# Expert loop: turn of inner two tiles and down product four tiles behind gate and up, with rings of four banks and buffers

## The chip, the core and the metric

The kernel runs on one core of a Trainium2 chip. Times are microseconds of device time for one execution, the median over the runs shown.

## The reference

Four sequences of 512 tokens with 512 features go through one block: a layer norm with modulation from `c`, a linear attention with rotary positions and residual, a second modulated norm, and a mixture of experts. The change lies in the experts alone. Cut to that:

```python
logits = x @ gate_w.T                          # 2048 tokens, 64 experts
topv, topi = top_k(logits, 8)
W = zeros(N, E).at[rows, topi].set(softmax(topv))
gu = einsum('nh,eih->nei', x, gu_w)            # H = 512, gate and up of 128 each
inter = silu(gu[..., :128]) * gu[..., 128:] * W[:, :, None]
out = einsum('nei,ehi->nh', inter, dp_w)       # back to 512
out = out + sigmoid(x @ sh_gate1_w.T) * shared_expert(x)
```

All data are float32. The kernel computes an expert only for the tokens that chose it.

## The kernel before, in words

**Stages.** Attention, norms, scores and the shared expert for four batches come first. The eight picks of each token are sorted by expert through a table in DRAM (L586). From some 378 us on the expert loop runs, and after it the eight results of each token are read back and summed (`late_row`, `late_pair`) and the output is written.

**Tiles.** A tile is 128 pairs of token and expert, all of one expert. With the reference's routing each expert has two or three tiles, 158 in all; they run in 20 rounds of eight (`ROUND`), so 160 with two empty ones. A round is written out; the rounds after the first are a loop over a register, with up to 23 passes of which those past the last used one are skipped.

**One tile t.** GpSimd gathers its 128 rows of x (`gather`, L624). TensorE turns them in four blocks (`turn`, L1678), ScalarE copies the result to SBUF (`take_x`, L820). Eight matmul instructions make gate and up, 128 columns each, in one PSUM bank (`gate_up`, L1683). ScalarE takes silu of the gate (`silu`, L826), VectorE multiplies it with up and the routing weight (`gated`, L1307). TensorE turns this inner tile (`turn_inter`, L1698), VectorE copies it (`take_inter`, L1321), TensorE multiplies it with the down weights (`down`, L1691, two instructions), VectorE copies the product (`take_y`, L1315), and GpSimd scatters its rows to DRAM (`put_rows`, L634).

**Order.** Every engine's order is written out by hand. In step t TensorE issues turn(t+2), gate_up(t), turn_inter(t-1), down(t-2). VectorE issues the row numbers for a gather seven tiles ahead (`tokens`, L1198), take_inter(t-1), gated(t), take_y(t-2). ScalarE issues take_x(t+2), `own_pairs` of t (routing weight and row numbers for the scatter, L835 and L836) and silu(t). GpSimd issues the gather of a later tile and put_rows(t). Semaphores count tiles. Two banks or buffers each hold gate and up (banks 2, 3), the turned inner tile (6, 7), the product (4, 5), and the SBUF tiles `act`, `inter` and `iT`; there are four buffers for y, eight for gathered rows and for row numbers.

**Weights.** SP loads the 768 KB of an expert into one of four slots (`load_w`, L483). `next_w` for expert e waits until the last down product of expert e-4 is done (the wait ends in the nop of L373) and until the load before has landed. For the last loads, from expert 61 on, SP also issues reads of finished rows: after each load, `read_early` waits for all scatters up to expert 57 (later 58) to land (`all_landed`, L526) and issues eight reads of 256 KB (L532). Further reads (`read_back`, L535) follow.

```python
for e in range(EXPERTS - 3, EV):
    next_w(e)
    n = e - (EXPERTS - 3)
    read_early(n // 2, range(TILES // 2 * (n % 2), TILES // 2 * (n % 2 + 1)))
```

**End.** After the loop TensorE has turn_inter of the last tile and two down products left, VectorE one take_inter and two take_y. Then VectorE adds five late pairs (L1363, L1364), on which the second part of the reads waits.

Of the kernel before, what the change touches and what calls it, by code (L numbers as in the profile page):

```python
# [27 lines left out]
P = 128  # L28
BATCH = 4
SEQ = 512  # L30
D = 512
# [21 lines left out]
YBUFS = 4  # L53
ROUNDS = EXPERT_TILES // ROUND
# [35 lines left out]
def build(nc, x_in, w_in, b_col, b_row, w_out, b_out, gates, experts, c_t, w_mod, tables, rope_rows,  # L90
# [8 lines left out]
    with ctx:  # L99
# [106 lines left out]
        act, inter, iT = ([region[5][:, (2 * j + i) * P:(2 * j + i + 1) * P] for i in range(2)] for j in range(3))  # L206
# [26 lines left out]


# [345 lines left out]
        def _(pool):  # L580
# [77 lines left out]
            def round_pool(r):  # L658
                for s in range(ROUND):
                    for n in ([AHEAD, AHEAD + 1] if s == 0 else [s + AHEAD + 1] if s + 1 < ROUND else []):  # L660
                        pool.wait_ge(s_gid, r * ROUND + n + 1)
                        gather(r * ROUND + n, n % ROUND)
                    put_rows(r * ROUND + s, s)
# [3 lines left out]
            with pool.Fori(1, ROUNDS) as r:  # L667
                with pool.If(r < used):
                    round_pool(r)
            for n in range(AHEAD):  # L670
# [9 lines left out]
        def _(sc):  # L680
# [141 lines left out]
            def silu(t, s):  # L822
                sc.wait_ge(s_G, t + 1)
                if not (isinstance(t, int) and t < 2):
                    sc.wait_ge(s_in, t - 1)
                sc.activation(act[s % 2], bank[2 + s % 2][:, 0:INNER], ACT.Silu).then_inc(s_sl, 1)  # L826
# [11 lines left out]
            def round_act(r):  # L838
                for s in range(ROUND):
                    take_x(r * ROUND + s + 2, s + 2)  # L840
# [21 lines left out]
        def _(ve):  # L862
# [438 lines left out]
            def gated(t, s):  # L1301
# [3 lines left out]
                if not (isinstance(t, int) and t < 2):  # L1305
                    ve.wait_ge(s_I, t - 1)
                ve.scalar_tensor_tensor(out=inter[s % 2], in0=bank[2 + s % 2][:, INNER:GU],  # L1307
                                        scalar=wgt[:, s:s + 1], in1=act[s % 2],
# [8 lines left out]
            def take_inter(t, s):  # L1317
                ve.wait_ge(s_I, t + 1)
                if not (isinstance(t, int) and t < 2):
                    ve.wait_ge(s_d, t - 1)  # L1320
                ve.tensor_copy(iT[s % 2], bank[6 + s % 2][:, 0:P]).then_inc(s_iT, 1)  # L1321
# [13 lines left out]
            def round_ve(r):  # L1335
                for s in range(ROUND):
# [5 lines left out]
                    if not (isinstance(t, int) and t < 1):  # L1342
                        take_inter(t - 1, (s - 1) % 2)
                    gated(t, s)
                    if not (isinstance(t, int) and t < 2):
                        take_y(t - 2, r if s >= 2 else r - 1, (s - 2) % ROUND)
# [6 lines left out]
            take_inter(used * ROUND - 1, ROUND - 1)  # L1353
            take_y(used * ROUND - 2, used - 1, ROUND - 2)
            take_y(used * ROUND - 1, used - 1, ROUND - 1)
# [35 lines left out]
        def _(pe):  # L1391
# [289 lines left out]
            def gate_up(t, s, w):  # L1681
                for k in range(KC):
                    mm = pe.matmul(bank[2 + s % 2][:, 0:GU], xT[s % 4][:, k, :], wqkv[:, bass.ds(w + k * GU, GU)],  # L1683
# [3 lines left out]
            def down(t, s, w):  # L1687
# [3 lines left out]
                pe.matmul(bank[4 + s % 2][:, :], iT[s % 2], wqkv[:, bass.ds(w + KC * GU, D)],  # L1691
                          start=True, stop=True).then_inc(s_d, 1)

            def turn_inter(t, s):
                pe.wait_ge(s_in, t + 1)
                if not (isinstance(t, int) and t < 2):
                    pe.wait_ge(s_iT, t - 1)
                pe.transpose(bank[6 + s % 2][:, 0:P], inter[s % 2], ident).then_inc(s_I, 1)  # L1698

            kept = [pe.alloc_register(n) for n in ("pe_last_but_one_at", "pe_last_at", "pe_next_at", "pe_next_loads")]  # L1700
# [6 lines left out]
            def round_pe(r):  # L1707
# [3 lines left out]
                if again:  # L1711
                    for i in range(3):
                        w[i - 2] = pe.snap(kept[i], min_val=0, max_val=(WSLOTS - 1) * WROW)
                    loaded[0] = pe.snap(kept[3], min_val=16, max_val=16 * EXPERTS)
                else:
                    w[0], loaded[0] = expert_of(r * ROUND)
                for s in range(ROUND):
                    t = r * ROUND + s
                    turn(t + 2, r + (s + 2) // ROUND, (s + 2) % ROUND)
                    pe.wait_ge(s_w, loaded[s])  # L1720
                    pe.wait_ge(s_xT, t + 1)
                    if not again and s == 0:
                        pe.wait_ge(s_sht, TPB * (HELD + 1))
                    gate_up(t, s, w[s])
                    w[s + 1], loaded[s + 1] = expert_of(t + 1)
                    if not again and s == 1:
                        pe.wait_ge(s_sht, TILES)
                    if again or t >= 1:
                        turn_inter(t - 1, (s - 1) % 2)
# [92 lines left out]
```

## Time and profile before

| | us |
|---|---|
| runs | 969.83, 966.76, 970.96 |
| median | 969.83 |
| profiled execution, its own time | 968.06 |
| its span, first to last instruction | 966.1 |
| mean granted TensorE clock | 0.973 |

The profiled execution is one more run. Busy time of an engine is given with its share of the span. Engines are PE (TensorE), PEld (its weight loads), DVE (VectorE), ACT (ScalarE), POOL (GpSimd) and SP, which only issues transfers. L12 is a line of the kernel before.

### The profile page before, as it was taken

How to read it: one execution, taken by the hardware profiler on the slowest of the kernel's cores; microseconds unless marked ns; L12 is line 12 of the kernel's file. 1: busy time of each engine (PE TensorE's matmuls, PEld its weight loads, DVE VectorE, ACT ScalarE, POOL GpSimd, SP SyncE). 2: the span in 40 equal slices, each digit the busy share in tenths (PEclk: the TensorE clock that was granted, in tenths of full speed). 3: DMA queues.
4: the chain of work that ended last, by engine and by line, in shares of the span. 5: the costliest groups of instructions: out<-in, count | busy, mean ns of one | idle time of the engine just before them, and what ended most of it. 6: DMA issues, size and time to landing. Idle time of an engine off the chain costs nothing.

```text
span 966.1 us, 18609 instructions
## 1 busy us (share of the span) xinstructions
PE 902.5 (93%) x3569; PEld 560.6 (58%) x3570; DVE 553.5 (57%) x1465; ACT 271.1 (28%) x789; POOL 478.2 (49%) x468
## 2 busy tenths in 40 slices
PE   6979999999999796899999999999999999998697
PEld 2424544354453443577777777777777777775243
DVE  3685776678768743344444444444444444444988
ACT  2021313123211301233333333333333333332000
POOL 0000025506516677666666657666657666666400
PEclk9988999999999699999999999999999999999799
DMA  9924003011202133577676778777768767898897
GB/s 340 330 78 153 0 1 103 1 44 36 69 0 61 56 118 119 175 247 244 228 244 220 273 248 273 279 237 241 238 233 278 244 242 235 279 403 325 330 419 305
DMA packets 68518, 192.06 MB, mean 199 GB/s; under 512 B 19926, under 2 KB 20438, under 8 KB 68104
## 3 DMA queue, kind: packets, MB, share of 16 engines
q1 hardware_dynamic: 38232, 120.28, 34.8%
q0 software_dynamic: 30256, 71.43, 22.4%
q8 instruction: 12, 0.20, 0.1%
q14 instruction: 18, 0.15, 0.0%
HBM read 158.98 MB, written 52.54 MB: 219 GB/s over the span
## 4 chain that ended last, share of the span: by engine, by line
PE 64%; DMA 9%; POOL 6%; DVE 5%; issue 5%; SPq 1%; DVEq 1%; ACT 0%; POOLq 0%
PE bank L1683 25%; PE bank L1691 13%; PE bank L1455 7%; PE bank L1678 6%; POOL slot_table L586 5%; PE bank L1502 5%; DMA wqkv<-in_experts 3%; PE bank L1752 3%; PE bank L1466 2%; PE bank L1698 2%; DMA front<-y_rows 1%; DMA wqkv<-y_rows 1%; DMA front<-h_rows,gid 1%; DMA slot_table<-pair,place 1%; PE bank L1566 1%
## 5 line engine op out<-in xcount | busy, mean ns | idle before, releaser
L1683 PE MATMUL bank<-wqkv,h2T 128*128 x1280 | 303.1, 380 | 0.3 <-DMA wqkv<-in_experts 0.3
L586 POOL DMA_INDIRECT slot_table<-pair,place x128 | 129.2, 1010 | 248.9 <-DVE place L1034 186.8
L1683 PEld LDWEIGHTS bank<-wqkv,h2T 128*128 128x128 f32 x1280 | 230.7, 190 | 25.4 <-issue 0.6
L634 POOL DMA_INDIRECT y_rows<-front,sid x160 | 165.1, 1032 | 119.1 <-issue 72.0
L624 POOL DMA_INDIRECT front<-h_rows,gid x167 | 172.6, 1034 | 58.6 <-issue 43.3
L1691 PE MATMUL bank<-wqkv,front 128*128 x320 | 164.2, 595 | 1.6 <-DVE front L1321 1.5
L820 ACT ACTIVATE h2T<-bank 128x512 f32<-128x512 f32 x162 | 96.7, 597 | 200.5 <-PE bank L1678 199.4
L1321 DVE COPY front<-bank 128x128 f32<-128x128 f32 x160 | 46.7, 292 | 166.4 <-PE bank L1698 163.8
L1315 DVE COPY front<-bank 128x512 f32<-128x512 f32 x160 | 110.7, 692 | 42.6 <-PE bank L1691 42.3
L1678 PEld LDWEIGHTS bank<-const,front 128*128 128x128 f32 x648 | 80.3, 141 | 92.9 <-issue 83.1
L1455 PE MATMUL bank<-wqkv,front 128*128 128x512 f32 x256 | 117.3, 610 | 7.9 <-DVEq L966 5.9
L1678 PE MATMUL bank<-const,front 128*128 128x128 f32 x648 | 97.5, 273 | 7.3 <-DMA front<-h_rows,gid 6.5
L1455 PEld LDWEIGHTS bank<-wqkv,front 128*128 128x128 f32 x256 | 48.4, 194 | 67.4 <-issue 58.8
L1198 DVE TENSOR_SCALAR gid<-tbl 128x1 int32 x167 | 25.7, 154 | 82.3 <-issue 69.0
L1502 PE MATMUL bank<-front 128*128 128x512 f32 x128 | 59.6, 619 | 3.3 <-DVE front L1024 3.2
L1307 DVE SCALAR_TENSOR_TENSOR front<-bank,wgt,front 128x128 f32<-128x128 f32 x160 | 56.2, 351 | 4.2 <-ACT front L826 3.7
L1466 PE MATMUL bank<-front,wqkv 128*128 128x512 f32 x128 | 58.1, 603 | 0.0
L826 ACT ACTIVATE front<-bank 128x128 f32<-128x128 f32 x160 | 44.3, 277 | 48.0 <-PE bank L1683 46.6
L835 ACT ACTIVATE wgt<-front 128x1 f32 x160 | 32.5, 203 | 87.0 <-DMA y_rows<-front,sid 45.4
L1691 PEld LDWEIGHTS bank<-wqkv,front 128*128 128x128 f32 x320 | 48.3, 191 | 14.5 <-issue 2.6
L1752 PE MATMUL bank<-front,const 128*128 128x512 f32 x92 | 43.1, 618 | 10.0 <-DMA front<-y_rows 10.0
L1698 PE MATMUL bank<-const,front 128*128 128x128 f32 x160 | 43.7, 273 | 1.0 <-issue 0.8
(251 smaller groups left out, 754.5 us busy)
## 6 DMA issues: line engine op xcount, KB each, us to landing
wqkv<-in_experts SPq DMA_DIRECT2D x64, 768.0 KB
front<-y_rows SPq DMA_DIRECT2D x20, 768.0 KB, 9.9
wqkv<-y_rows SPq DMA_DIRECT2D x12, 768.0 KB, 12.3
front<-in_w_mod SPq DMA_DIRECT2D x5, 1024.0 KB, 11.8
x<-in_x SPq DMA_DIRECT2D x4, 1024.0 KB, 11.8
h_rows<-h SPq DMA_DIRECT2D x4, 1024.0 KB, 4.6
out_dram<-x SPq DMA_DIRECT2D x16, 256.0 KB, 8.3
wqkv<-in_w_in SPq DMA_DIRECT2D x3, 1024.0 KB, 13.5
```

Source lines behind the costliest of these rows:

```text
L586: pool.indirect_dma_start(out=slots[:, :], out_offset=bass.IndirectOffsetOnAxis(ap=place[b % 2][:, i, k:k + 1], axis=0), in_=pair[:, b * T ...
L624: pool.indirect_dma_start(out=xg[s], out_offset=None, in_=h2_rows[:, :], in_offset=bass.IndirectOffsetOnAxis(ap=gid[:, s:s + 1], axis=0), ...
L634: pool.indirect_dma_start(out=y_rows[:, :], out_offset=bass.IndirectOffsetOnAxis(ap=sid[:, s:s + 1], axis=0), in_=yb[s % YBUFS], in_offset ...
L820: sc.activation(h2T[:, s % 4, :], bank[s % 2][:, :], ACT.Copy).then_inc(s_xT, 1)
L1315: ve.tensor_copy(yb[s % YBUFS], bank[4 + s % 2][:, :]).then_inc(s_y, 1)
L1455: mm = pe.matmul(bank[2 + j][:, :], hT[:, k, i * P:(i + 1) * P], win[:, k, (j + 1) * D:(j + 2) * D], start=(k == 0), stop=(k == KC - 1))
L1466: mm = pe.matmul(bank[4 + c % 2][:, :], win[:, k, c * P:(c + 1) * P], hT[:, k, :], start=(k == 0), stop=(k == KC - 1))
L1502: mm = pe.matmul(bank[4 + i % 2][:, :], qT[:, k, i * P:(i + 1) * P], woa[:, k, :], start=(k == 0), stop=(k == KC - 1))
L1678: mm = pe.transpose(bank[s % 2][:, k * P:(k + 1) * P], xg[s][:, k * P:(k + 1) * P], ident)
L1683: mm = pe.matmul(bank[2 + s % 2][:, 0:GU], xT[s % 4][:, k, :], wqkv[:, bass.ds(w + k * GU, GU)], start=(k == 0), stop=(k == KC - 1))
L1691: pe.matmul(bank[4 + s % 2][:, :], iT[s % 2], wqkv[:, bass.ds(w + KC * GU, D)], start=True, stop=True).then_inc(s_d, 1)
L1752: return pe.matmul(sum_bank[g % BACK][:, :], ident, back[g % BACK][k], start=(k == BY_PE - 1), stop=(k == BY_PE - 2))
```

## The change

`turn_inter` and `take_inter` lag two tiles behind gate and up in place of one, `down` and `take_y` four in place of two. GpSimd's `put_rows` moves two tiles back in its order. Gate and up go round four banks (2, 3, 6, 7) in place of two, and the turned inner tile shares the bank of its own gate and up, in columns 256 to 383. `act`, `inter` and `iT` have four buffers. The wait of `turn_inter` for a free bank moves to `gate_up`. TensorE keeps the weight offsets of four earlier tiles, not two, from round to round. x is turned two tiles ahead, as before. What is left after the loop is longer by as much as the lags grew.

```diff
--- before.py
+++ after.py
@@ -51,6 +51,12 @@
 YBUFS = 4
+RING = 4
+TURN_AHEAD = 2
+FIRST_TURNS = [(n + TURN_AHEAD,) for n in range(ROUND)]
+INTER_BACK = 2
+STORE_BACK = 2
+DOWN_BACK = 4
 ROUNDS = EXPERT_TILES // ROUND
@@ -203,7 +209,8 @@
         xT = [h2T[:, i, :].rearrange("p (k t) -> p k t", k=KC) for i in range(4)]
-        act, inter, iT = ([region[5][:, (2 * j + i) * P:(2 * j + i + 1) * P] for i in range(2)] for j in range(3))
+        act = [region[3][:, 3 * D + i * P:3 * D + (i + 1) * P] for i in range(RING)]
+        inter, iT = ([region[5][:, (RING * j + i) * P:(RING * j + i + 1) * P] for i in range(RING)] for j in range(2))
         yb = [region[4][:, i * D:(i + 1) * D] for i in range(YBUFS)]
@@ -231,6 +238,10 @@
 
+
+        tile_bank = [bank[i] for i in (2, 3, 6, 7)]
+        gu_bank = [b[:, 0:GU] for b in tile_bank]
+        inter_bank = [b[:, GU:GU + P] for b in tile_bank]
 
@@ -660,13 +671,16 @@
                         gather(r * ROUND + n, n % ROUND)
-                    put_rows(r * ROUND + s, s)
+                    if not isinstance(r, int) or s >= STORE_BACK:
+                        put_rows(r * ROUND + s - STORE_BACK, (s - STORE_BACK) % ROUND)
 
...
                     round_pool(r)
+            for n in range(STORE_BACK):
+                put_rows(used * ROUND - STORE_BACK + n, ROUND - STORE_BACK + n)
             for n in range(AHEAD):
@@ -821,9 +835,9 @@
                 sc.wait_ge(s_G, t + 1)
-                if not (isinstance(t, int) and t < 2):
-                    sc.wait_ge(s_in, t - 1)
-                sc.activation(act[s % 2], bank[2 + s % 2][:, 0:INNER], ACT.Silu).then_inc(s_sl, 1)
+                if not (isinstance(t, int) and t < RING):
+                    sc.wait_ge(s_in, t - RING + 1)
+                sc.activation(act[s % RING], gu_bank[s % RING][:, 0:INNER], ACT.Silu).then_inc(s_sl, 1)
 
@@ -837,7 +851,8 @@
                 for s in range(ROUND):
-                    take_x(r * ROUND + s + 2, s + 2)
+                    for n in FIRST_TURNS[s] if isinstance(r, int) else [s + TURN_AHEAD]:
+                        take_x(r * ROUND + n, n)
                     if not isinstance(r, int):
@@ -1302,10 +1317,10 @@
                 ve.wait_ge(s_sl, t + 1)
-                if not (isinstance(t, int) and t < 2):
-                    ve.wait_ge(s_I, t - 1)
-                ve.scalar_tensor_tensor(out=inter[s % 2], in0=bank[2 + s % 2][:, INNER:GU],
-                                        scalar=wgt[:, s:s + 1], in1=act[s % 2],
+                if not (isinstance(t, int) and t < RING):
+                    ve.wait_ge(s_I, t - RING + 1)
+                ve.scalar_tensor_tensor(out=inter[s % RING], in0=gu_bank[s % RING][:, INNER:GU],
+                                        scalar=wgt[:, s:s + 1], in1=act[s % RING],
                                         op0=ALU.mult, op1=ALU.mult).then_inc(s_in, 1)
@@ -1316,9 +1331,9 @@
                 ve.wait_ge(s_I, t + 1)
-                if not (isinstance(t, int) and t < 2):
-                    ve.wait_ge(s_d, t - 1)
-                ve.tensor_copy(iT[s % 2], bank[6 + s % 2][:, 0:P]).then_inc(s_iT, 1)
+                if not (isinstance(t, int) and t < RING):
+                    ve.wait_ge(s_d, t - RING + 1)
+                ve.tensor_copy(iT[s % RING], inter_bank[s % RING]).then_inc(s_iT, 1)
 
@@ -1339,20 +1354,21 @@
                         tokens(t + AHEAD, (s + AHEAD) % ROUND)
-                    if not (isinstance(t, int) and t < 1):
-                        take_inter(t - 1, (s - 1) % 2)
+                    if not (isinstance(t, int) and t < INTER_BACK):
+                        take_inter(t - INTER_BACK, (s - INTER_BACK) % ROUND)
                     gated(t, s)
-                    if not (isinstance(t, int) and t < 2):
-                        take_y(t - 2, r if s >= 2 else r - 1, (s - 2) % ROUND)
+                    if not (isinstance(t, int) and t < DOWN_BACK):
+                        take_y(t - DOWN_BACK, r if s >= DOWN_BACK else r - 1, (s - DOWN_BACK) % ROUND)
 
...
                     round_ve(r)
-            take_inter(used * ROUND - 1, ROUND - 1)
-            take_y(used * ROUND - 2, used - 1, ROUND - 2)
-            take_y(used * ROUND - 1, used - 1, ROUND - 1)
+            for n in range(DOWN_BACK):
+                if n < INTER_BACK:
+                    take_inter(used * ROUND - INTER_BACK + n, ROUND - INTER_BACK + n)
+                take_y(used * ROUND - DOWN_BACK + n, used - 1, ROUND - DOWN_BACK + n)
 
@@ -1679,8 +1695,10 @@
             def gate_up(t, s, w):
+                if not (isinstance(t, int) and t < RING):
+                    pe.wait_ge(s_iT, t - RING + 1)
                 for k in range(KC):
-                    mm = pe.matmul(bank[2 + s % 2][:, 0:GU], xT[s % 4][:, k, :], wqkv[:, bass.ds(w + k * GU, GU)],
+                    mm = pe.matmul(gu_bank[s % RING], xT[s % 4][:, k, :], wqkv[:, bass.ds(w + k * GU, GU)],
                                    start=(k == 0), stop=(k == KC - 1))
@@ -1688,16 +1706,15 @@
                     pe.wait_ge(s_y, t - 1)
-                pe.matmul(bank[4 + s % 2][:, :], iT[s % 2], wqkv[:, bass.ds(w + KC * GU, D)],
+                pe.matmul(bank[4 + s % 2][:, :], iT[s % RING], wqkv[:, bass.ds(w + KC * GU, D)],
                           start=True, stop=True).then_inc(s_d, 1)
...
                 pe.wait_ge(s_in, t + 1)
-                if not (isinstance(t, int) and t < 2):
-                    pe.wait_ge(s_iT, t - 1)
-                pe.transpose(bank[6 + s % 2][:, 0:P], inter[s % 2], ident).then_inc(s_I, 1)
-
-            kept = [pe.alloc_register(n) for n in ("pe_last_but_one_at", "pe_last_at", "pe_next_at", "pe_next_loads")]
+                pe.transpose(inter_bank[s % RING], inter[s % RING], ident).then_inc(s_I, 1)
+
+            kept = [pe.alloc_register(f"pe_at_{DOWN_BACK - n}_back") for n in range(DOWN_BACK + 1)]
+            kept_loads = pe.alloc_register("pe_next_loads")
 
@@ -1709,29 +1726,32 @@
                 if again:
-                    for i in range(3):
-                        w[i - 2] = pe.snap(kept[i], min_val=0, max_val=(WSLOTS - 1) * WROW)
-                    loaded[0] = pe.snap(kept[3], min_val=16, max_val=16 * EXPERTS)
+                    for i in range(DOWN_BACK + 1):
+                        w[i - DOWN_BACK] = pe.snap(kept[i], min_val=0, max_val=(WSLOTS - 1) * WROW)
+                    loaded[0] = pe.snap(kept_loads, min_val=16, max_val=16 * EXPERTS)
                 else:
...
                     t = r * ROUND + s
-                    turn(t + 2, r + (s + 2) // ROUND, (s + 2) % ROUND)
+                    for n in [s + TURN_AHEAD] if again else FIRST_TURNS[s]:
+                        turn(r * ROUND + n, r + n // ROUND, n % ROUND)
                     pe.wait_ge(s_w, loaded[s])
...
                         pe.wait_ge(s_sht, TPB * (HELD + 1))
+                    if not again and s in (2, 3):
+                        pe.wait_ge(s_sht, TPB * LAST + s - 1)
                     gate_up(t, s, w[s])
                     w[s + 1], loaded[s + 1] = expert_of(t + 1)
-                    if not again and s == 1:
+                    if again or t >= INTER_BACK:
+                        turn_inter(t - INTER_BACK, (s - INTER_BACK) % ROUND)
+                    if not again and t == DOWN_BACK:
                         pe.wait_ge(s_sht, TILES)
-                    if again or t >= 1:
-                        turn_inter(t - 1, (s - 1) % 2)
-                    if again or t >= 2:
-                        down(t - 2, (s - 2) % 2, w[s - 2])
-                for i in range(3):
-                    pe.reg_mov(kept[i], w[ROUND - 2 + i])
-                pe.reg_mov(kept[3], loaded[ROUND])
+                    if again or t >= DOWN_BACK:
+                        down(t - DOWN_BACK, (s - DOWN_BACK) % ROUND, w[s - DOWN_BACK])
+                for i in range(DOWN_BACK + 1):
+                    pe.reg_mov(kept[i], w[ROUND - DOWN_BACK + i])
+                pe.reg_mov(kept_loads, loaded[ROUND])
 
@@ -1743,15 +1763,16 @@
             end = used * ROUND
-            turn_inter(end - 1, 1)
-            for n in range(2):
-                down(end - 2 + n, n, pe.snap(kept[n], min_val=0, max_val=(WSLOTS - 1) * WROW))
+            for n in range(DOWN_BACK):
+                if n < INTER_BACK:
+                    turn_inter(end - INTER_BACK + n, ROUND - INTER_BACK + n)
+                down(end - DOWN_BACK + n, ROUND - DOWN_BACK + n, pe.snap(kept[n], min_val=0, max_val=(WSLOTS - 1) * WROW))
 
...
 
-            pe.wait_ge(s_xT, end + 2)
+            pe.wait_ge(s_xT, end + TURN_AHEAD)
             apart(pe)
...
                 late_row(g, BY_PE - 1).then_inc(s_row3, 1)
```

## Rows read from the trace of the kernel before

**Rows 1.** The page, part 1: busy time of each engine.

```profile
PE 902.5 (93%) x3569; PEld 560.6 (58%) x3570; DVE 553.5 (57%) x1465; ACT 271.1 (28%) x789; POOL 478.2 (49%) x468
```

**Rows 2.** Stretches of the expert loop: length, busy time by engine, clock, DMA.

```profile
core 0: us, PE busy (x) PEld busy (x) DVE busy (x) ACT busy (x) POOL busy (x), PEclk, DMA share, GB/s
378.40:413.10 34.70, 28.13 (x132) 20.08 (x131) 10.57 (x35) 10.44 (x36) 22.71 (x23) 1.00 0.53 163
413.10:573.00 159.90, 159.90 (x767) 119.98 (x766) 74.52 (x205) 59.42 (x204) 102.79 (x100) 1.00 0.71 240
579.80:849.50 269.70, 269.70 (x1292) 202.39 (x1291) 124.88 (x344) 100.38 (x344) 178.41 (x173) 1.00 0.76 255
```

**Rows 3.** Timeline of PE, one tile: start, duration, line, output and input, count.

```profile
601.37 0.60 PE L1678 MATMUL bank<-const,front 128*128 128x128 f32 x4
601.81 1.89 PE L1683 MATMUL bank<-wqkv,h2T 128*128 x8
603.54 0.27 PE L1698 MATMUL bank<-const,front 128*128 128x128 f32 x1
603.65 1.02 PE L1691 MATMUL bank<-wqkv,front 128*128 x2
604.51 0.60 PE L1678 MATMUL bank<-const,front 128*128 128x128 f32 x4
```

**Rows 4.** Waits from 378 to 892 us: total us, times, longest.

```profile
PE bank L1678 <- DMA front<-h_rows,gid: 6.5, 5, 2.8
PE bank L1691 <- DVE front L1321: 1.5, 1, 1.5
```

**Rows 5.** Waits of SP's queue from 410 to 826 us: total us, times, longest.

```profile
SPq L373 <- PE bank L1691: 313.1, 54, 8.3
SPq L373 <- DMA wqkv<-in_experts: 4.5, 4, 2.0
```

**Rows 6.** Timeline of SP: weight loads, first issue's start to last issue's end, count.

```profile
601.99 12.89 SPq L483 DMA_DIRECT2D wqkv<-in_experts  x3
...
425.83 7.88 SPq L483 DMA_DIRECT2D wqkv<-in_experts  x2
```

**Rows 7.** The chain that ended last, before the loop's end: start, us, what.

```profile
829.59 0.88 PE bank L1691 x2
...
832.02 4.43 DMA y_rows<-front,sid
...
841.45 7.98 DMA wqkv<-in_experts
...
849.49 12.63 DMA wqkv<-in_experts
...
862.18 10.08 DMA wqkv<-in_experts
```

**Rows 8.** Timeline of PE: first gate-up groups of experts 63 and 64.

```profile
862.63 1.89 PE L1683 MATMUL bank<-wqkv,h2T 128*128 x8
...
872.52 1.99 PE L1683 MATMUL bank<-wqkv,h2T 128*128 x8 [0.32 <-DMA wqkv<-in_experts]
```

**Rows 9.** DMA queues from 849.5 to 862.2 us: packets, MB, share of 16 engines.

```profile
q1 hardware_dynamic: 1541, 3.33, 68.2%
q0 software_dynamic: 677, 1.78, 36.0%
```

**Rows 10.** Stretches just before the loop, columns as in rows 2.

```profile
366.90:371.40 4.50, 0.04 (x2) 0.02 (x1) 0.97 (x4) 0.00 (x0) 3.58 (x4) 0.99 0.91 325
371.40:374.70 3.30, 3.30 (x4) 1.50 (x5) 3.22 (x5) 0.00 (x0) 2.39 (x4) 0.50 0.06 15
```

**Rows 11.** Timeline of PE and DVE at the loop's end, from the last gate-up.

```profile
885.16 1.89 PE L1683 MATMUL bank<-wqkv,h2T 128*128 x8
...
891.36 0.29 DVE L1321 COPY front<-bank 128x128 f32<-128x128 f32 x1 [2.61 <-issue]
...
891.80 1.12 PE L1691 MATMUL bank<-wqkv,front 128*128 x2 [1.52 <-DVE front L1321]
892.96 0.69 DVE L1315 COPY front<-bank 128x512 f32<-128x512 f32 x1 [0.69 <-PE bank L1691]
```

## The prediction, made before the change was run

> **What bounds the kernel now.** I read the page's busy shares first, then the stretches of the expert loop, then one tile, then the queue that loads the weights. The page gives TensorE 902.5 of 966.1 us [rows 1], but its matmuls overlap, so this alone doesn't say that the array is full. The stretches do: from 413.1 to 573.0 us and from 579.8 to 849.5 us PE has no idle time at all, at granted clock 1.00 (2.4 GHz) [rows 2]. One tile shows why: the four turns of x start at 601.37, the eight gate-up matmuls at 601.81, the turn of inner at 603.54, the two matmuls of the down product at 603.65, the next turns at 604.51 [rows 3]. So 0.44 + 1.73 + 0.11 + 0.86 = 3.14 us per tile, each group starting when the one before it has been streamed. From 378.4 us to 885.16, the start of the last of 160 gate-up groups [rows 11], are 506.76 us; 159 steps of 3.136 us (269.70 us are 86 of them [rows 2]) are 498.62. Only 8.1 us of the loop are irregular, most of it at its start, where 6.6 of the first 34.7 us are idle [rows 2], waiting for gathers of x [rows 4].
>
> In the loop PE waited for VectorE's copy of the turned inner tile once, 1.5 us, and that is after the last round [rows 4, 11]. The waits that the change moves further off are not late now.
>
> What is near its limit is the weights. A load goes out when the down products of the expert four before it are done: 54 times SP waited for that, four times for the landing of the load before [rows 5].
>
> **Part by part, the loop.** Order and number of PE's instructions per tile stay: turn(t+2), gate_up(t), then turn_inter of t-2 in place of t-1 and down of t-4 in place of t-2. x was turned two tiles ahead before, too. So the 3.14 us stay: term 0. What hides the further waits: gate_up now waits for the copy of t-4, which VectorE made two steps earlier; two more register reads and two more moves per round run while PE streams queued matmuls. If these lost their cover the start waits for gathers would only be joined by some tenths. No row shows gate-up and the turned tile in one bank. It costs nothing up to one more turn slot, 0.11 us a tile [rows 3] or 17.6 us in all; I take zero, since no engine still reads that bank when PE turns into it, two steps behind; so that end stays out of the range. A gain of this kind is excluded: the streams are as long as before.
>
> **Scatter.** It leaves two steps (6.27 us) later after its gate-up, and so does POOL's place for it, so gathers behind it go out when they did. ScalarE's read of the row numbers of t waits for the scatter of t-8 to land. One scatter is issued 2.4 us after its down began and takes 4.4 us [rows 7]; with the down 1.8 us into its step that is 8.7 us, and four steps are left, 12.5 us: no cost, with 4 us of cover. VectorE's copy of y waits for the scatter four tiles back, four steps before and after.
>
> **Weights inside the loop.** A load is used after three experts' tiles less the two steps by which down lags; now less four. Experts have two or three tiles. Where three in a row have two, loads go out 6.27 us apart [rows 6] and the lead was 4 steps or 12.5 us; it becomes 2 steps or 6.3 us. (The 12.89 us that three issues take are two steps of 6.27 and 0.35 for the last issue itself.) A load that held up the next one took 7.5 us: two issues take 7.88 us [rows 6], and only four loads held one up. So most loads still come in time. Between 0 and 2 us, I take +0.3.
>
> **The last weights.** Here SP does more than load: between the loads of experts 61 to 64 it waits for all scatters of expert 57 to land and issues reads of finished rows. The chain runs: down at 829.59, scatter at 832.02, landed 4.43 us later, reads issued, load 62 at 841.45 (7.98 us), load 63 at 849.49 (12.63), load 64 at 862.18 (10.08) [rows 7]. PE starts expert 63 at 862.63, 0.5 us after its weights, and expert 64 at 872.52, after a wait of 0.3 us for them [rows 8]. There is no slack at either. The whole chain hangs on a down product, which comes 6.27 us later. By the chain's own durations load 63 lands at 868.4 and PE waits 5.8 us. I make that shorter: gathers and scatters (the software queue) held 36.0% of the engines in this stretch, the hardware queue 68.2% [rows 9], and about 1.5 us into the wait they dry up. The other 4.3 us of loading then take 2.9: landed at 867.0, wait 4.4 us. Load 64 then lands at 877.1 and starts at 877.4: +4.9 us against 872.52.
>
> The Trainium skill ("DMA: Bandwidth & Descriptors", section Queues, rings and completion order) says that each engine goes round the queue rows packet by packet. The two shares agree with it; without such sharing the wait would be 5.8 us instead of 4.4 and the forecast 979.2.
>
> Such a pause may also cost clock. After 4.5 us with hardly any matmul PE ran from 371.4 to 374.7 us at granted clock 0.50, the 1.2 GHz level [rows 10]. Half of 3.3 us would be 1.65 us lost; it falls into expert 63's tiles and is partly hidden by the wait for load 64. I add 0.5 us: +5.4 us for this part, bounds 0 (the reads make room) and 7.5 (6.27 and most of the clock's cost).
>
> **The drain.** Four down products instead of two are left after the last round. Before, the last gate-up started at 885.16, VectorE was out of its loop at 891.36, the last down began at 891.80 and the last copy of y at 892.96 [rows 11], 7.8 us after that gate-up. Now VectorE leaves its loop no sooner and then has two copies of inner and four of y, where one of inner and one of y followed. Each down needs a free one of two banks, so they go in step with the copies: copies of 0.29 and 0.69 us in turn, then two downs of 0.86 and the last copy: some 1.8 us more. The last copy also waits for the scatter four back, issued two steps later: +0.5 us. Together +2.3 us, bounds 1.3 and 3.5. All that follows (five pairs of late sums on VectorE, then the reads behind them) starts after that copy, so none of it is covered.
>
> **Start.** Stalls there end with gathers; turns stay two ahead and POOL's first gathers keep their place. Two downs are done later, but they are counted in the drain: 0, bounds -0.6 and +1.
>
> **Sum.** 0 + 0.3 + 5.4 + 2.3 + 0 = +8.0 us. The profiled execution took 968.06 us, 1.96 us more than its span; so 976.1. The median of the runs, 969.83, is 1.8 us above it: forecast 977.8 us.
>
> **Rivals.** (a) Not slower: the last loads make up for the late start. It is decided at load 63: if it lands within 6.8 us of its issue (12.63 less 5.8), PE doesn't wait there. The row on the 7.5 us load [rows 6] shows that a load can be this quick when no reads stand before it; against it, about 2 MB of reads still stand ahead. Then only the drain's 2.3 and 0.3 us remain: 970.7, by the median 972.4. Chance 0.20.
>
> (b) Faster: the deeper rings fill the irregular 8.1 us and nothing is added: 960.0, by the median 961.7. For it only the idle share of the start [rows 2] speaks. Against it, those waits are for gathers [rows 4]. Chance 0.07. The Trainium skill ("Perfetto Trace Analysis", section Identifying Performance Opportunities) says that a gap which repeats on the engine that should be full can mean too few buffers for the next tile. By that rule deeper rings would help if the gap repeated; the trace shows none from tile to tile.
>
> (c) Slower still: loads come late inside the loop. With a lead of 6.3 us and a load of 7.5 us, each case costs 1.2 us and each wait of PE moves all that follows; at six such places 7 us: 983.1, by the median 984.8. For it: loads go in series, so one late load delays the next. Against it: four waits on a landing in 54 loads [rows 5]. Chance 0.13.
>
> That the change does nothing of what it says can be excluded from the diff; only the turn of x is where it was.
>
> **Numbers.** The main case has 0.60. About half a per cent, 4.8 us, is what a measurement can tell from no change: faster is below 965.0, slower above 974.7. The main case lies above that but for 0.03, and (c) wholly; (a) lies within, (b) below but for 0.01. Slower 0.57 + 0.13 = 0.70; same 0.03 + 0.20 + 0.01 = 0.24; faster 0.06. The range leaves out (b), the quicker part of (a) and the worst of (c): 969 to 987 us; the main case's own is 974 to 983.
>
> **What would show it.** Right: steps of 3.14 us in the loop with no idle PE; a wait of PE for weights of 4 to 6 us some 25 us before the loop's end, with granted clock 0.50 close behind it; loads 62 to 64 going out about 6 us later against their expert's tiles; last copy of y about 9.5 us after the last gate-up starts. Wrong: a step other than 3.14 us; PE reaching expert 64 within 2 us of 872.52; a wait for weights in mid-loop; a wait of ScalarE for scatters that PE feels.

## The result, and the profile after

| | us |
|---|---|
| after, median of 4 runs | 981.2 (980.38 to 983.73) |
| before, median of 4 runs beside them | 968.9 (966.76 to 970.96) |
| ratio after / before | 1.0131, 95% interval 1.0111 to 1.0150 |
| profiled execution after, its own time and its span | 981.64, 979.5 |

The change makes the kernel 12.3 us slower. Between the two profiled executions the span grew by 13.4 us. I cut it at the starts of the first and the last of the 160 gate-up groups:

| us | before | after | difference |
|---|---|---|---|
| up to the first gate-up | 378.40 | 379.99 | +1.6 |
| first to last gate-up (the loop) | 506.76 | 514.63 | +7.9 |
| last gate-up to the end (the tail) | 81.0 | 84.9 | +3.9 |

The first line is not the change's: the runs below, whose work up to there is the same, have their first gate-up anywhere from 378.4 to 381.9 us.

TensorE is as busy as it was; page, part 1, against [rows 1]:

```profile
PE 908.1 (93%) x3569; PEld 564.3 (58%) x3570; DVE 556.0 (57%) x1465; ACT 270.8 (28%) x789; POOL 476.1 (49%) x468
```

Timeline of PE: one tile, to be read against [rows 3], and below it the gate-up groups that had to wait (start, duration, line, operation, in brackets the idle time and what ended it):

```profile
604.32 1.89 PE L1701 MATMUL bank<-wqkv,h2T 128*128 x8
606.05 0.27 PE L1714 MATMUL bank<-const,front 128*128 128x128 f32 x1
606.15 1.02 PE L1709 MATMUL bank<-wqkv,front 128*128 x2
607.02 0.60 PE L1694 MATMUL bank<-const,front 128*128 128x128 f32 x4
607.45 1.89 PE L1701 MATMUL bank<-wqkv,h2T 128*128 x8
...
858.69 1.99 PE L1701 MATMUL bank<-wqkv,h2T 128*128 x8 [0.87 <-DMA wqkv<-in_experts]
...
869.79 3.77 PE L1701 MATMUL bank<-wqkv,h2T 128*128 x8 [4.57 <-DMA wqkv<-in_experts]
873.36 0.42 PE L1714 MATMUL bank<-const,front 128*128 128x128 f32 x1
873.57 1.92 PE L1709 MATMUL bank<-wqkv,front 128*128 x2
875.28 0.68 PE L1694 MATMUL bank<-const,front 128*128 128x128 f32 x4
875.80 1.89 PE L1701 MATMUL bank<-wqkv,h2T 128*128 x8
```

From gate-up to gate-up are 3.13 us, as before. At 869.79, expert 63, PE had waited 4.57 us; its tile then took 6.01 us in place of 3.14, and the turn of inner 0.42 where it takes 0.27. That is the clock, as the stretches show (length, busy time by engine, granted clock, DMA share, GB/s; the first two answer to [rows 2], the others lie around the wait):

```profile
413.10:573.00 159.90, 159.90 (x767) 120.01 (x766) 74.67 (x206) 59.53 (x205) 103.02 (x101) 1.00 0.72 241
580.80:850.50 269.70, 268.20 (x1281) 200.66 (x1280) 124.91 (x343) 98.77 (x340) 175.81 (x171) 1.00 0.76 251
...
864.00:869.70 5.70, 1.23 (x6) 0.50 (x4) 1.42 (x4) 1.03 (x4) 3.34 (x4) 0.90 1.04 396
869.70:875.50 5.80, 5.71 (x13) 3.75 (x14) 0.62 (x2) 0.28 (x1) 0.00 (x0) 0.51 1.05 396
```

In the long stretch PE now idles 1.5 us; before, it had none. The waits from 378 to 905 us, against [rows 4] (total us, times, longest), and those of SP's queue from 410 to 835 us, against [rows 5]:

```profile
PE bank L1701 <- DMA wqkv<-in_experts: 6.8, 4, 4.6
PE bank L1694 <- DMA front<-h_rows,gid: 6.1, 4, 2.2
PE bank L1714 <- issue: 1.3, 1, 1.3
PE bank L1709 <- DVE front L1336: 0.7, 1, 0.7
```

```profile
SPq L384 <- PE bank L1709: 319.7, 55, 7.7
SPq L384 <- DMA wqkv<-in_experts: 6.2, 7, 1.8
```

Before, one wait for weights was left, of 0.3 us [rows 8]; now they are four. The two in mid-loop (steps of 4.29 and 3.42 us) cost 1.4 us, the one at 858.69 1.1, the one at 869.79 4.7 by its step of 7.87, and the slow tile behind it 2.9: 10.1 us. Against it stand the wait for expert 64, now gone (0.5), and a start of the loop 2.3 us shorter; the start hangs on gathers, and from the first gate-up to the thirteenth the kernels below, e8 apart, took anywhere from 39.5 to 44.3 us (before 44.1, after 41.8), so I don't credit the change with it. 10.1 - 0.5 - 2.3 = 7.3 of the 7.9; the rest are tenths.

The chain of waits, against [rows 7] (start, us, what):

```profile
836.87 0.87 PE bank L1709 x2
...
839.29 3.99 DMA y_rows<-front,sid
...
847.91 10.51 DMA wqkv<-in_experts
858.49 11.07 DMA wqkv<-in_experts
...
908.50 8.06 DVE wqkv L1379
919.06 12.82 DMA wqkv<-y_rows
```

Down, scatter, load 62, load 63 stand 6.5 to 9.0 us later on the clock than before. In the tail GpSimd issues four scatters behind its last gather, where two were left before; timeline of POOL and then of VectorE, against [rows 11]:

```profile
902.40 1.03 POOL L645 DMA_INDIRECT y_rows<-front,sid  x1 [1.00 <-DVE front L1330]
903.74 1.00 POOL L645 DMA_INDIRECT y_rows<-front,sid  x1 [0.31 <-issue]
905.82 1.50 POOL L645 DMA_INDIRECT y_rows<-front,sid  x1 [1.07 <-issue]
907.62 1.01 POOL L645 DMA_INDIRECT y_rows<-front,sid  x1 [0.30 <-issue]
...
903.83 0.69 DVE L1330 COPY front<-bank 128x512 f32<-128x512 f32 x1 [0.17 <-PE bank L1709]
...
907.81 0.69 DVE L1380 TENSOR_TENSOR bias_kv<-bias_kv,wqkv 128x512 f32<-128x512 f32 x1
908.42 8.13 DVE L1379 TENSOR_TENSOR wqkv<-wqkv 128x512 f32<-128x512 f32 x1
```

Counted from the start of the last gate-up (894.62), the last copy of y ends at +9.9 us (before +8.5), the last scatter is issued by +14.0 (before +10.7), and SP's reads behind all scatters begin at +19.3 (before +14.7). Two things stand there for the 3.9 us, then: the scatters, and the late sum of 8.13 us through which the chain goes.

### The profile page after: what moved, and what is told of

The parts are those of the page before. It is cut to its first block, busy times and chain, and to the rows that moved or that the text cites. A ratio compares the mean times of both kernels' runs of the same rounds, so it can differ in the third digit from the quotient of the medians.

```text
span 979.5 us, 18508 instructions
## 1 busy us (share of the span) xinstructions
PE 908.1 (93%) x3569; PEld 564.3 (58%) x3570; DVE 556.0 (57%) x1465; ACT 270.8 (28%) x789; POOL 476.1 (49%) x468
## 4 chain that ended last, share of the span: by engine, by line
PE 65%; DMA 9%; POOL 6%; DVE 6%; issue 5%; SPq 1%; DVEq 0%; ACT 0%; POOLq 0%
PE bank L1701 26%; PE bank L1709 13%; PE bank L1471 7%; PE bank L1694 6%; POOL slot_table L597 5%; PE bank L1518 4%; DMA wqkv<-in_experts 4%; PE bank L1773 3%; PE bank L1482 2%; PE bank L1714 2%; DMA front<-y_rows 2%; DMA wqkv<-y_rows 1%; DMA slot_table<-pair,place 1%; DVE wqkv L1379 1%; PE bank L1582 1%
## 5 line engine op out<-in xcount | busy, mean ns | idle before, releaser
L1701 PE MATMUL bank<-wqkv,h2T 128*128 x1280 | 306.3, 383 | 6.9 <-DMA wqkv<-in_experts 6.8
## 6 DMA issues: line engine op xcount, KB each, us to landing
wqkv<-in_w_in SPq DMA_DIRECT2D x3, 1024.0 KB, 13.5
```

Of the source, the lines that this page charges most:

```text
L1701: mm = pe.matmul(gu_bank[s % RING], xT[s % 4][:, k, :], wqkv[:, bass.ds(w + k * GU, GU)], start=(k == 0), stop=(k == KC - 1))
```

## The experiments

Times are medians. The other columns are from each profiled execution: the start of the last gate-up (the loop and what lies ahead of it); "wait, next" is PE's wait ahead of expert 63 and the step from that gate-up to the next one (3.14 us undisturbed); the tail behind the last gate-up's start.

| kernel | us | ratio to before, 95% | last gate-up | wait, next | tail |
|---|---|---|---|---|---|
| before | 968.9 | | 885.2 | none, 3.1 | 81.0 |
| after | 981.2 | 1.0131 (1.0111 to 1.0150) | 894.6 | 4.6, 6.0 | 84.9 |
| e1 rings of four, lags of before | 968.8 | 0.999 (0.998 to 1.000) | 886.0 | 0.5, 3.2 | 81.0 |
| e2 lags of two, three | 973.6 | 1.0052 (1.0032 to 1.0072) | 887.6 | 1.9, 4.9 | 83.9 |
| e8 lags of one, one | 992.8 | 1.0239 (1.0219 to 1.0259) | 910.2 | none, 3.3 | 81.7 |
| e5 before, SP waits two tiles longer | 977.6 | 1.0072 (1.0055 to 1.0089) | 894.8 | 4.5, 4.9 | 81.2 |
| e9 the same for weights alone | 974.8 | 1.0065 (1.0044 to 1.0085) | 890.0 | 2.6, 4.9 | 81.1 |
| e10 the same for scatters alone | 974.1 | 1.0059 (1.0038 to 1.0081) | 891.2 | 2.5, 4.9 | 81.0 |
| e3 after, loads ahead of reads | 978.9 | 1.0085 (1.0057 to 1.0113) | 887.0 | none, 3.1 | 89.6 |
| e4 before, loads ahead of reads | 968.6 | 0.9995 (0.9984 to 1.0007) | 885.1 | none, 3.1 | 80.9 |
| e6 after, GpSimd's sums held | 982.2 | 1.0105 (1.0075 to 1.0135) | 896.6 | 6.3, 5.2 | 84.9 |
| e7 before, GpSimd's sums held | 968.6 | 0.9992 (0.9979 to 1.0005) | 885.6 | none, 3.2 | 82.5 |
| e11 after without two scatters | 977.5 | 1.0077 (1.0059 to 1.0095) | 895.2 | 5.3, 4.7 | 82.5 |
| e12 e1 without two scatters | 970.0 | 1.0009 (0.9998 to 1.0020) | 884.3 | 1.0, 3.2 | 82.6 |

After, e6 and e11 do the same up to the loop's end: the wait at expert 63 is 4.6 to 6.3 us from one execution to another, so a difference of 2 us in one profile is none.

**Are the rings worth anything by themselves? (e1)** The new banks and buffers, with the lags of before:

```diff
-INTER_BACK = 2
-STORE_BACK = 2
-DOWN_BACK = 4
+INTER_BACK = 1
+STORE_BACK = 0
+DOWN_BACK = 2
```

> The rings of four banks and buffers stay, the lags go back to one tile for the turn of inner and two for the down product, and the scatter to its old place. If the loss comes from the lags (down products that free weights and finish rows 6.3 us later, and a longer drain), the time is that of before, 969 us give or take 2, with at most 0.5 us of waiting for weights in the loop. If it comes from the rings themselves (turn of inner in the bank of gate and up, more waits and registers), most of the 12.3 us stays, about 979 to 981 us, and the step is longer than 3.14 us or irregular.

968.8 us, ratio 0.999: the rings, the bank that gate-up and the turned tile share, and the wait moved to gate-up cost nothing and bring nothing. All of the 12.3 us comes with the lags, the scatter's place in GpSimd's order among them.

**Is the loop's loss the later release? (e5, e9, e10)** The kernel before, its order kept, with SP alone made to wait for two more tiles. e5 adds the two tiles to the waits for downs and for landed scatters, in the two lines shown and in a third, the wait for downs ahead of the reads behind the last load; e9 changes the first line alone, e10 the second alone:

```diff
-                done = sp.value_load(cum_i[0:1, bass.ds(e - WSLOTS, 1)], min_val=1, max_val=EXPERT_TILES)
+                done = sp.value_load(cum_i[0:1, bass.ds(e - WSLOTS, 1)], min_val=1, max_val=EXPERT_TILES) + 2
...
-                tiles = sp.value_load(cum_i[0:1, e:e + 1], min_val=e, max_val=EXPERT_TILES)
+                tiles = sp.value_load(cum_i[0:1, e:e + 1], min_val=e, max_val=EXPERT_TILES) + 2
...
```

> The kernel before, in which only SP's waits on down products and on landed scatters want two more tiles. This is the release of the weights and rows as in the change, without its lags on the compute engines. If that release makes the loop's part of the loss, the wait for expert 63 is 4 to 6 us, the clock falls behind it, and the loop from first to last gate-up is 6 to 9 us longer than before; the drain stays as before, so 975 to 978 us in all. If the lags on TensorE or VectorE cost the time, this stays at 969 us.

> The kernel before, in which only the wait for down products that frees a slot for the next weights wants two more tiles; the wait for landed scatters is as before. If the late release of the weights makes the loss in the loop, this repeats the 8.2 us of the run in which both waits came late. If it is the scatters that SP waits for ahead of its reads, which hold the last loads back, only the waits in mid-loop stay: 1 to 2 us, 970.5 to 972 us.

> The counterpart: only SP's wait for landed scatters wants two more tiles, slots are freed as before. If SP's reads of finished rows stand between a late scatter and the last loads, the wait for expert 63 is 4 to 5 us and the clock falls behind it: 6 to 7.5 us in the loop, 975 to 977 us. If the release of slots is what counts, less than 2 us.

In e5 the last gate-up starts at 894.8 us, in after at 894.6, and e5's tail is that of before. Timeline of PE, e5 (gate-up is L1683 there):

```profile
871.08 2.87 PE L1683 MATMUL bank<-wqkv,h2T 128*128 x8 [4.45 <-DMA wqkv<-in_experts]
876.00 1.89 PE L1683 MATMUL bank<-wqkv,h2T 128*128 x8
```

So two tiles of later release, with nothing else changed, make the loop's loss, as near as profiles that differ by some 2 us can tell; the medians agree (7.9 us lost in e5, against 12.3 with 3.9 of them in the tail). No part of it is left for TensorE's new order. Which wait carries it was not as expected: each alone gives 5 to 6 us of time and a wait of some 2.5 us (e9, then e10):

```profile
866.29 2.50 PE L1683 MATMUL bank<-wqkv,h2T 128*128 x8 [2.57 <-DMA wqkv<-in_experts]
```

```profile
867.51 3.05 PE L1683 MATMUL bank<-wqkv,h2T 128*128 x8 [2.46 <-DMA wqkv<-in_experts]
...
867.50:872.40 4.90, 4.89 (x15) 3.41 (x16) 0.72 (x3) 0.28 (x1) 1.02 (x1) 0.65 1.06 392
```

The waits stand one behind the other on SP, so either holds up loads 62 to 64, and by the medians the two together (7.9 us over the kernel beside them) cost less than their sum (5.8 and 5.0). That fits with part of the one wait passing while SP stands in the other, but no run here separates them further.

**Can the loads be kept early? (e3, e4)** SP issues the load of the next expert ahead of a group of reads, in the kernel after (e3) and in the one before (e4):

```diff
+            next_w(EXPERTS - 3)
             for e in range(EXPERTS - 3, EV):
-                next_w(e)
+                if e + 1 < EV:
+                    next_w(e + 1)
```

> The changed kernel, but SP issues the loads of experts 62, 63 and 64 each one group of reads earlier. If the 4.6 us wait for expert 63 and the 2.9 us at the lower clock behind it come from reads that stand ahead of the loads on SP, both go, and the 0.9 us at expert 62: 7 to 8.5 us less in the loop, 973 to 975 us, if the reads that now come later cost nothing. If loads are late only because slots come free later, less than 2 us goes. If the later reads end the kernel instead, the loop is shorter and the stage behind it longer by as much.

> Before, with the load of the next expert ahead of each group of reads. If moving the reads behind the loads is what gave back 4.7 us behind the loop in the changed kernel, the loop gains nothing here (no wait at expert 63 to begin with), the reads come later, and the time grows by 3 to 6 us, to 972 to 975. If the give-back was tied to the later drain alone, the time stays at 969 +- 1.5, and the last loads merely land earlier.

In e3 no wait for experts 62 to 64 is left and the last gate-up starts 7.6 us sooner than in after, but the tail grows by 4.7: by the medians 2.3 us are gained. In e4 the same edit costs nothing. One thing that differs is when the DMA engines get their work (stretches, columns as above; e3, then e4):

```profile
838.00:849.00 11.00, 11.00 (x54) 8.07 (x54) 5.72 (x15) 3.99 (x14) 6.43 (x7) 1.00 0.74 251
...
882.00:893.00 11.00, 10.22 (x42) 6.21 (x40) 4.20 (x11) 2.91 (x11) 8.46 (x9) 1.00 1.04 408
```

```profile
838.00:849.00 11.00, 11.00 (x54) 8.23 (x53) 4.84 (x15) 4.20 (x16) 6.34 (x7) 1.00 0.97 331
...
882.00:893.00 11.00, 8.66 (x34) 5.20 (x33) 4.33 (x12) 2.35 (x8) 7.72 (x8) 1.00 0.73 287
```

Loads and early reads fill the engines (share 1.0 and some 400 GB/s) until they are done. In e4 they are nearly full from 838 us on and no longer from 882 us on; in e3 the release is two tiles later, the engines move 251 in place of 331 GB/s from 838 to 849 us, and they are still full from 882 to 893 us, when the last scatters need them. VectorE's last copy of y then waits for a scatter, and the late pairs begin 1.8 us later after the last gate-up than in the kernel after (+11.6 in place of +9.8).

Most of the 4.7 us, by the trace, came behind that, from a late sum (VectorE's timeline of e3, then SP's waits from 880 to 930 us):

```profile
897.95 0.69 DVE L1332 COPY front<-bank 128x512 f32<-128x512 f32 x1 [1.93 <-DMA y_rows<-front,sid]
...
900.60 8.13 DVE L1382 TENSOR_TENSOR bias_kv<-bias_kv,front 128x512 f32<-128x512 f32 x1
...
SPq L566 <- DVE bias_kv L1382: 8.4, 1, 8.4
```

One late sum took 8.13 us, as in the kernel after, beside GpSimd's sums. There it was one of the fourth pair; here, with the pairs later, it was one of the second, and SP waits for that pair ahead of the reads behind all scatters. SP waited 8.4 us and those reads began at +23.0 us in place of +19.3: 3.7 of the 4.7 us. So the loads can be kept early, and what the tail paid for it here was in large part this sum, not the order of the queue alone. That is read from the trace: e3 with GpSimd's sums held was not run, and how much of the 7.6 us it would keep stays open. Of the two outcomes expected for e4 the second came: the reads' new place costs nothing in itself.

**What sets the tail? (e6, e7, e11, e12)** In e6 and e7 GpSimd's sums wait until VectorE's late pairs are done; in e11 and e12 the last two scatters are left out (tiles 158 and 159, empty with this routing), and SP waits for those of the other 158 tiles, for the gathers and for the first late pair. e12 has e1's lags with `STORE_BACK` at two.

```diff
+            pool.wait_ge(s_pre, BACK)
             for g in range(FIRST_SUMS, TILES):
                 pool.tensor_tensor(early[0][g], early[0][g], early[1][g], ALU.add).then_inc(s_pool_sum, 1)
```

```diff
-            for n in range(STORE_BACK):
-                put_rows(used * ROUND - STORE_BACK + n, ROUND - STORE_BACK + n)
...
-            for landed in s_sc:
-                sp.wait_ge(landed, used * (16 * ROUND // YBUFS))
+            for j, landed in enumerate(s_sc):
+                sp.wait_ge(landed, 16 * (40 if j < 2 else 39))
+            for n in range(AHEAD):
+                sp.wait_ge(s_xg[n], 16 * 21)
+            sp.wait_ge(s_pre, 1)
```

> The changed kernel, but GpSimd's six sums wait until VectorE's five late pairs are done. If the one late sum of 8.1 us and the slow ones are held up by GpSimd's sums beside them, the ten late sums take about 7 us instead of 14.2, and the kernel is 5 to 7 us shorter, 974 to 976 us. If they are held up by the reads and scatters in flight, the late sums stay at 12 us or more and the time at 981 us.

> Before, with GpSimd's sums of early rows held until VectorE's five late pairs are done. If the reads behind the late pairs end the run before the change (after the last gate-up: the late pairs' end near 20 us, SP's first read that waits for the scatters at 14.7), the late pairs shrink from 11.7 to about 7 us, those reads go out some 4 us sooner and the time falls by 2 to 4 us, to 965 to 967. If the scatters and the reads behind them end it, as they did in the changed kernel, the time stays at 969 +- 1.5.

> The changed kernel without its last two scatters (tiles 158 and 159, which are empty with this routing); SP waits for the scatters of the other 158 tiles, for the gathers and for the first late pair. If the row of scatters on GpSimd sets the end, the last one that counts ends 10.1 us after the last gate-up in place of 14.0, the reads that wait for all scatters go out near 15.4 in place of 19.3, the tail shrinks from 84.9 to 81 or 82 and the time falls by 3 to 4 us, to 977 to 978.5. If VectorE's copies and late pairs set it, as the prediction had it, the tail stays at 84.9 and the time at 981 +- 1.5.

> The rings of four with the lags of before (turn of inner one, down two), the scatter two tiles later in GpSimd's order, and without the last two scatters, waits as in the kernel beside it. If the row of scatters set the end of the kernel before as well, the reads that wait for all scatters go out near 11 to 12 us after the last gate-up in place of 14.7, the tail shrinks from 81 to 77 or 78 and the time is 965 to 967. If something else sets it there, 969 +- 1.5.

e6 answers the chain. Its late sums all took 0.69 us, 6.7 together in place of 14.2, and the tail stayed at 84.9 us. The sum of 8.13 us was on the chain, but it held up nothing that the scatters didn't hold up as long; where two paths end close together, the chain shows one. e7 says the same of the kernel before.

e11 shows the other path. The last scatter was issued by +10.1 us in place of +14.0, the time fell by 3.7 us and the tail by 2.4. That is short of the 3 to 4 expected of the tail, since the late pairs are next. SP's waits in e11's tail from 884 us (total, times, longest) and VectorE's timeline:

```profile
SPq L564 <- DVE bias_kv L1381: 4.1, 2, 2.9
SPq L564 <- DVE kcos L1381: 2.4, 2, 1.9
...
906.30 1.75 DVE L1380 TENSOR_TENSOR front<-front 128x512 f32<-128x512 f32 x1
908.09 1.63 DVE L1381 TENSOR_TENSOR bias_kv<-bias_kv,front 128x512 f32<-128x512 f32 x1
```

With two scatters less GpSimd begins its sums at +10.8 us in place of +14.0, and beside them each late sum takes 1.63 to 1.75 us. e12 has the same at +6.6 us, and there it undoes the gain (VectorE's timeline and SP's waits of e12):

```profile
892.50 1.45 DVE L1380 TENSOR_TENSOR front<-front 128x512 f32<-128x512 f32 x1
893.99 1.64 DVE L1381 TENSOR_TENSOR rows_b<-rows_b,front 128x512 f32<-128x512 f32 x1
...
SPq L564 <- DVE bias_kv L1381: 3.2, 2, 2.9
```

SP waited 2.9 us for a slowed pair, and the reads behind the scatters began at +16.1 us, not at the expected 11 to 12. So with the lags of before the scatters alone don't set the tail. With those of the change they set it first: without two of them 2.4 of the 3.9 us are back, and the slowed pairs stand behind them. Neither e11 nor e12 was run with GpSimd's sums held as well, so whether the two together would give the whole 3.9 us back stays open.

**More or less lag? (e2, e8)** e2 is the change with `INTER_BACK`, `DOWN_BACK`, `STORE_BACK` at 2, 3, 1. e8 has 1, 1, 0, with the turn of inner ahead of gate-up, so that its down can follow in the same step.

> The changed kernel with the down product three tiles behind instead of four, the scatter one place back instead of two. If the loss comes by steps of the lag, SP's chain is 3.1 us late instead of 6.3: a wait of 1.5 to 3 us for expert 63, little or no fall of the clock, 2.5 to 4 us in the loop. If the drain is set by scatters that GpSimd issues one after the other behind its loop, 1.3 to 2 us per tile of lag, the stage behind the last gate-up is 1.5 to 2.2 us longer than before (half of 3.9). In all 973 to 975 us. If the loss has a threshold at four (the deeper turn of inner), it stays near 981 or falls to 969.

> The other way: the turn of inner of t-1 stands ahead of gate and up of t, and the down product of t-1 right behind them, so the lag is one tile where it was two. If every tile of lag costs by the late weights and by the drain, one less than before gives back the 0.5 us of waiting for the last weights and 1.3 to 2 us of the drain: 967 to 968 us. If TensorE must now wait for VectorE's product or copy, the step grows above 3.14 us: 0.1 us a tile would make 985 us.

By down's lag of two, three and four tiles (e1, e2, after) the wait at expert 63 is 0.5, 1.9 and 4.6 us, the tail 81.0, 83.9 and 84.9: each tile of lag costs, in both places. A lag of one costs more by far. Timeline of PE in e8:

```profile
601.23 0.60 PE L1694 MATMUL bank<-const,front 128*128 128x128 f32 x4
601.67 0.27 PE L1714 MATMUL bank<-const,front 128*128 128x128 f32 x1
601.86 1.99 PE L1701 MATMUL bank<-wqkv,h2T 128*128 x8
603.68 1.02 PE L1709 MATMUL bank<-wqkv,front 128*128 x2
604.54 0.60 PE L1694 MATMUL bank<-const,front 128*128 128x128 f32 x4
```

The turn of inner holds its place for 0.19 us in place of 0.11, gate-up for 1.82 in place of 1.73: 3.31 us for this tile, where the others take 3.1 to 3.9. The profile names no wait for it, and which hand-over it is stays open. No version beat the kernel before; e1, e4, e7 and e12 equal it.

## Why the prediction was right or wrong

The forecast was 977.8 us and slower; measured were 981.2, inside the range, 3.4 us above the forecast. In the loop the mechanism held in kind and place; in the drain it named the wrong engine. Three of the terms were too small.

**Step of the loop, term 0: right.** 3.13 us with all lags and banks changed, and e1 for the rings alone. Rival (b) falls with it: PE's irregular start waits for gathers in both kernels, and rings don't shorten it.

**Weights inside the loop, +0.3: too small.** Two waits cost 1.4 us. This was within the bounds given, and three landings more held up a load (7 against 4). The prediction also named a wait for weights in mid-loop as a sign of being wrong, and that sign came, twice; at 1.4 us it isn't rival (c), which needed six such places and 7 us.

**The last weights, +5.4: the right chain, the wrong size.** The wait at expert 63 is 4.57 us where 4.4 were predicted, though not quite by the predicted way: load 63 went out 9.0 us later, not 6.27, because load 62 took 10.51 us in place of 7.98, and then was itself quicker than before, 11.07 against 12.63. That the wait still comes out near 4.4 is luck in part: load 63 landed at 869.6, 2.6 us later than the predicted 867.0, and PE, held up on its way, would have reached expert 63 at 865.1, 2.4 us later than the 862.6 it was reckoned from. Load 62 was late for its own expert, which no step had (+1.1). Rival (a) needed load 63 to land within 6.8 us.

The step that failed most is the clock, "I add 0.5 us". After the wait PE ran at granted clock 0.51, the 1.2 GHz level, for 5.8 us (the stretch from 869.70), not for 3.3, and 2.9 us were lost. The cover that was to hide most of it, a wait for load 64, wasn't there: that load took 8.1 us in place of 10.08 and landed while PE still worked on expert 63. So the term is 1.1 + 4.7 + 2.9 - 0.5 = 8.2 us, beyond its upper bound of 7.5.

The sharing of the DMA engines, which the forecast drew on, isn't settled by these runs: the shorter load 63 fits it, the longer load 62 doesn't, and why that one took longer stays open.

**The drain, +2.3: the wrong engine.** The sentence that failed is "All that follows (...) starts after that copy". The last copy of y came 1.4 us later, less than predicted. What follows starts after the last scatter has landed: GpSimd has two more to issue behind its last gather, the four 1.3 to 2.1 us apart, and its way out of the loop (1.07 us idle) now lies among them; 3.3 us later for the last issue, 3.9 for the tail. The change moved `put_rows` in GpSimd's order, and I counted what that does to gathers, not what it leaves for the end.

**Start, 0.** The profiled loop began 1.6 us later and ran 2.3 us shorter in its first tiles. Both are within what the other kernels scatter.

Without that scatter the terms measured are 1.4 + 8.2 + 3.9 = 13.5 us, where 8.0 were predicted; the medians differ by 12.3.

## What to carry to other kernels

A longer pipeline lag is paid for where the last stage gives something back: count, for each buffer or slot released by it, how many steps of lead are left, first of all in the stretch where the DMA engines are already full; and count the drain on the engine with the slowest instruction for one tile, not on the one with the most of them. If the stream engine shows no idle time from tile to tile, deeper rings have nothing to fill, and the shortest lag that keeps it so is the best one. Before shortening an operation that the chain names, look for a second path that ends within a few microseconds of it.

## What the runs showed of the hardware that was not expected

**Short pauses cost clock.** After waits of 1.9 us (e2), 2.5 us (e10) and 2.6 us (e9) the next tile took 4.92 us in place of 3.14, at a granted clock of 0.65 over it in e10, so 1.8 us more than the wait itself. After the wait of 0.87 us at 858.69 the next tile took 3.24 us. After 1.0 us in e12 it took 3.23 us as well. So of the 5 to 6 us that e9 and e10 lose about a third is clock.

**A VectorE sum beside GpSimd's sums.** The same 128x512 sum takes 0.69 us alone, 1.45 to 1.75 us beside GpSimd's, and in three of the kernels (after, e2, e3) one sum took 8.13 or 8.14 us: each time the one that began 0.2 us ahead of GpSimd's first sum, and it ended 0.6 us behind its last. Held apart, in e6 and e7, all ten take 0.69. The Trainium skill ("SBUF — State Buffer", section Who interferes with whom) says that a VectorE instruction with two SBUF inputs contends with a GpSimd instruction that reads SBUF; the traces agree. In the kernel after the slow sum cost the run nothing, because the scatters were waited for as long (e6); in e3 SP waited 8.4 us for it.
